# Experts fetch their own rows: a mixture-of-experts layer without a send stage and with an ordered return

**Trace summary.** How to read it: one execution, slowest core, us unless ns; L and a number is a source line. 1 busy time by engine, 2 the same in 40 slices (tenths; PEclk the granted TensorE clock), 3 DMA queues, 4 the chain that set the end, 5 groups by cost and what they waited for, 6 DMA issues and landing times. The chain is left out here.

```text
span 6496.2 us, 75470 instructions
## 1 busy us (share of the span) xinstructions
PE 4626.9 (71%) x19533; PEld 3217.3 (50%) x19533; DVE 3573.5 (55%) x11156; ACT 1709.5 (26%) x5806; POOL 2952.5 (45%) x3095
## 2 busy tenths in 40 slices
PE   2978878885493996775692778639567774877568
PEld 1645656664472443444351555437445553555355
DVE  8867757665144225555006777711157775777732
ACT  1921111110231110001111444313234443444312
POOL 3777747774203007771103766220357651766200
PEclk9989989995796997775896777659767776677659
DMA  2024444441562333331322444226434441434200
GB/s 84 19 81 119 118 99 118 118 118 30 169 207 70 147 142 113 105 105 29 105 68 68 128 116 118 46 76 201 136 117 124 116 100 59 127 110 113 44 9 20
DMA packets 302018, 649.05 MB, mean 100 GB/s; under 512 B 63289, under 2 KB 176314, under 8 KB 297978
## 3 DMA queue, kind: packets, MB, share of 16 engines
q0 software_dynamic: 144448, 384.05, 22.3%
q1 hardware_dynamic: 157242, 261.20, 11.7%
HBM read 512.22 MB, written 132.80 MB: 99 GB/s over the span
## 5 line engine op out<-in xcount | busy, mean ns | idle before, releaser
L1896 POOL DMA_INDIRECT gat_edges_got<-wide_table,gat_edges_index x1248 | 1208.9, 969 | 778.7 <-DVE gat_edges_index L1914 404.3
L2107 PE MATMUL gat_edges_agg<-gat_edges_got,gat_edges_hot 128*128 128x260 f32 x2496 | 1020.2, 555 | 350.4 <-DVE gat_edges_got L1978 251.7
L797 POOL DMA_INDIRECT sage_edges_got<-rows_table,sage_edges_index x832 | 790.0, 949 | 323.8 <-issue 251.0
L2107 PEld LDWEIGHTS gat_edges_agg<-gat_edges_got,gat_edges_hot 128*128 128x128 f32 x2496 | 608.5, 269 | 632.6 <-DVE gat_edges_got L1978 278.0
L2061 ACT ACTIVATE gat_edges_got<-gat_edges_got 128x64 f32<-128x64 f32 x3120 | 753.3, 334 | 0.1
L852 PE MATMUL sage_edges_agg<-sage_edges_got,sage_edges_hot 128*128 128x260 f32 x1664 | 536.5, 435 | 159.0 <-DVE sage_edges_hot L813 87.9
L797 POOL DMA_INDIRECT rel_edges_got<-related_table,rel_edges_index x416 | 393.9, 947 | 524.7 <-SPq L74 398.3
L1988 DVE TENSOR_TENSOR AGG<-AGG,gat_edges_agg 128x260 f32 x1248 | 529.3, 424 | 50.1 <-PE gat_edges_agg L2107 27.9
L852 PE MATMUL rel_edges_agg<-rel_edges_got,rel_edges_hot 128*128 128x256 f32 x832 | 342.0, 523 | 142.7 <-DVE rel_edges_hot L811 68.7
L852 PEld LDWEIGHTS sage_edges_agg<-sage_edges_got,sage_edges_hot 128*128 128x128 f32 x1664 | 292.2, 206 | 281.7 <-DVE sage_edges_hot L813 180.0
L839 DVE TENSOR_TENSOR AGG<-AGG,sage_edges_agg 128x260 f32 x832 | 349.4, 420 | 143.1 <-PE sage_edges_agg L852 137.9
(11 more groups left out here) (477 smaller groups left out, 7574.2 us busy)
## 6 DMA issues: line engine op xcount, KB each, us to landing
related_table<-rel_outs SPq DMA_DIRECT2D x25, 2048.0 KB, 6.3
gat_edges_cold<-cold_hot SPq DMA_DIRECT2D x78, 512.0 KB, 3.9
ffn_experts_w1s<-in_L_ffn_W_dram SPq DMA_DIRECT2D x64, 512.0 KB, 4.6
ffn_experts_w2s<-in_L_ffn_W_dram SPq DMA_DIRECT2D x64, 512.0 KB, 5.8
gat_edges_got<-wide_table,gat_edges_index POOLq DMA_INDIRECT x1248
ffn_experts_rows<-taken_rows SPq DMA_DIRECT2D x64, 256.0 KB, 2.7
made_rows<-ffn_experts_outs POOLq DMA_DIRECT2D x64, 256.0 KB, 5.3
sage_edges_got<-rows_table,sage_edges_index POOLq DMA_INDIRECT x832, 2.8
```

The source lines that it names most:

```text
L797: gp.indirect_dma_start(out=got[:, r, 0:D], out_offset=None, in_=table, in_offset=bass.IndirectOffsetOnAxis(ap=index[:, r:r + 1], axis=0)) ...
L1896: gp.indirect_dma_start(out=got[:, k, :], out_offset=None, in_=table, in_offset=bass.IndirectOffsetOnAxis(ap=index[:, k:k + 1], axis=0)).t ...
L2107: nc.tensor.matmul(agg[:, c % BANKS, 0:TW], hot[:, c % RING, :], rows_of(b, k), start=True, stop=True).then_inc(summed, 1)
```

**Timings so far.**

| what | value |
|---|---|
| median of three runs | 6506.86 us |
| the profiled execution's own time | 6497.76 us |
| its span, first to last instruction | 6496.2 us |
| mean granted TensorE clock | 0.79 of full speed |
| PE busy | 4626.9 us, 71% of the span |
| DVE busy | 3573.5 us, 55% |
| POOL busy | 2952.5 us, 45% |
| bytes moved by DMA | 649.05 MB, mean 100 GB/s |

**Reference program.**

```python
# ffn0: top 2 of 8 experts, softmax of the two logits as shares; gelu inside
y = y + y_e * w_full[..., e, None]
# ffn1: one expert per node with room for C = ceil(1.25 * T / 8) nodes each; relu inside
y_tok = ybuf[idx, pos_g] * (prb * kept)[:, None]
y = jnp.nan_to_num(y, nan=0.0, posinf=10000.0, neginf=-10000.0)
# ffn2: top 2 of 8 experts, both with weight 1; gelu inside
out = jnp.einsum('ted,te->td', y, mf)
```

**Modification.** The change takes out the stage `send_rows`, the table `taken` and the two gather stages, and does the following in their place.

- `normed_logits` takes a `table`; SP stores the rows of `m.XN` to it in five transfers of 640 KB, each when its five tiles are ready.
- The places stages get a `SlotSource`: instead of each node's row in the table, it finds for each row (slot) the node that sits there. DVE builds one-hot matrices over the 128 lanes and over the 64 (pair) or 32 (capacity) columns of slots, PE sums their products over 25 tiles and 2 or 1 choices into one PSUM tile, and DVE decodes it into `m.TOKEN` (which row of the table to read) and `m.TO` (which row of `made` to write: choice times 3200 plus node; empty slots get rows behind these). Each f32 matmul is two passes on PE.
- In the experts stages POOL gathers 128 rows for each indirect DMA straight into `rows`, and scatters each 128 results to `made` by `m.TO`. Gathers run three chunks ahead (two experts in the capacity layer). `turn` waits for the rows alone, the first matmul for the weights.
- In the capacity layer DVE scales each result tile and does the nan_to_num there, 10 operations on 128x256, before the scatter.
- One stage `add_made` takes the place of both gather stages: SP and ACT load `made` in order of nodes, 640 KB at a time (10 transfers in a pair layer, 5 in the capacity layer), and DVE adds each tile, times its share, to x.
- `place_edges` clears only the 75 padding rows of each choice in `made`; its zero buffer is now 75x256.

```diff
@@ place_edges
-        zeros = st.sb("zeros", [P, cleared_rows // P * D // 4])
+        zeros = st.sb("zeros", [NP - N, D])
-            for k in range(4):
-                sp.dma_start(cleared[k * quarter:(k + 1) * quarter, :].rearrange("(p t) d -> p (t d)", p=P), zeros[:, :]).then_inc(clearing, 16)
+            for k in range(2):
+                sp.dma_start(cleared[k * NP + N:(k + 1) * NP, :], zeros[:, :]).then_inc(clearing, 16)
@@ normed_logits, SP
+            if table is not None:
+                for g in range(NI):
+                    sp.wait_ge(normed.ready, (g + 1) * U)
+                    sp.dma_start(table[g * U * P:(g + 1) * U * P, :].rearrange("(t p) d -> p t d", p=P), m.XN[:, g * U:(g + 1) * U, :]).then_inc(stored, 16)
+                sp.wait_ge(stored, 16 * NI)
@@ new class SlotSource
+    def vector(self, v, me):
...
+        for k in range(self.choices):
+            me.step(v.tensor_tensor(self.there[:, k, :, :], m.iota[:, 0:columns].unsqueeze(1).broadcast_to([P, NT, columns]),
+                                    self.column[:, k, :].unsqueeze(2).broadcast_to([P, NT, columns]), ALU.is_equal))
+            for j, value in enumerate((self.value[:, k, :], m.SCALE[:, :] if self.scaled else None)[0:self.kinds]):
+                v.tensor_tensor(self.filled[:, k, :, j, :], self.there[:, k, :, :], value.unsqueeze(2).broadcast_to([P, NT, columns]),
+                                ALU.mult).then_inc(self.filled_in, 1)
+            v.tensor_tensor(self.lanes[:, k, :, :], m.iota[:, :].unsqueeze(1).broadcast_to([P, NT, P]),
+                            self.lane[:, k, :].unsqueeze(2).broadcast_to([P, NT, P]), ALU.is_equal).then_inc(self.lanes_in, 1)
+    def tensor(self, pe):
+        found = self.found[:, 0:self.kinds * self.columns]
+        for k in range(self.choices):
+            pe.wait_ge(self.filled_in, (k + 1) * self.kinds)
+            pe.wait_ge(self.lanes_in, k + 1)
+            for t in range(NT):
+                ins = self.nc.tensor.matmul(found, self.lanes[:, k, t, :], self.filled[:, k, t, :, :].rearrange("p j c -> p (j c)"),
+                                            start=(k == 0 and t == 0), stop=(k == self.choices - 1 and t == NT - 1))
@@ experts_by_chunk, SP and POOL (experts_with_room alike)
-                    sp.dma_start(rows[:, u, :, :], taken_rows[bass.ds(c * room, room), :].rearrange("(t p) d -> p t d", p=P)).then_inc(w_in[u], 16)
-                    gp.dma_start(made_rows[bass.ds(c * room, room), :].rearrange("(t p) d -> p t d", p=P), outs[:, u, :, :]).then_inc(stored[u], 16)
+            def gather(c):
+                for j in range(RT):
+                    n = c * RT + j
+                    gp.indirect_dma_start(out=rows[:, c % B, j, :], out_offset=None, in_=table,
+                                          in_offset=bass.IndirectOffsetOnAxis(ap=m.TOKEN[:, n:n + 1], axis=0)).then_inc(rows_in[c % B], 16)
+            def scatter(c):
+                for j in range(RT):
+                    n = c * RT + j
+                    gp.wait_ge(out_taken, YB + n + 1)
+                    gp.indirect_dma_start(out=made_rows, out_offset=bass.IndirectOffsetOnAxis(ap=m.TO[:, n:n + 1], axis=0),
+                                          in_=outs[:, c % B, j, :], in_offset=None).then_inc(stored[c % B], 16)
+            for c in range(B - 1):
+                gather(c)
+            for c in range(chunks):
+                if c + B - 1 < chunks:
+                    if c:
+                        gp.wait_ge(turned_in, c)
+                    gather(c + B - 1)
+                if c:
+                    scatter(c - 1)
@@ experts_by_chunk, PE and DVE
-                    pe.wait_ge(w_in[u], i * 64 + 64)
+                    pe.wait_ge(rows_in[u], i * (16 * RT) + 16 * RT)
...
                     pe.wait_ge(cols_in, c + 2)
+                    pe.wait_ge(w_in[u], i * 48 + 48)
...
-                    v.wait_ge(outs_free, c + 1)
+                    if turn is not None:
+                        v.wait_ge(stored[u], turn * (16 * RT) + 16 * RT)
@@ experts_with_room, DVE: the ten operations of one tile
+                ins = v.tensor_scalar(val[:, :], out[:, j % YB, 0:D], scale, None, ALU.mult)
+                me.step(ins)
+                v.sem_inc(out_taken)
+                me.count(v.tensor_scalar(there, val[:, :], 0.0, -FLT_MAX, ALU.min, ALU.max))
+                me.count(v.tensor_scalar(high[:, :], val[:, :], 0.0, FLT_MAX, ALU.max, ALU.min))
+                me.step(v.tensor_scalar(mask[:, :], val[:, :], -FLT_MAX, None, ALU.is_lt))
+                me.count(v.scalar_tensor_tensor(out=mask[:, :], in0=val[:, :], scalar=FLT_MAX, in1=mask[:, :], op0=ALU.is_gt, op1=ALU.subtract))
+                me.step(v.tensor_tensor(there, there, high[:, :], ALU.add))
...
@@ new stage add_made
+        order = [(k, g) for g in range(NI) for k in range(K)]
+        def load(eng, q):
+            for n, (k, g) in enumerate(order):
+                if n % QUEUES == q:
+                    eng.dma_start(got[:, k, g * U:(g + 1) * U, :],
+                                  rows[k * NP + g * U * P:k * NP + (g + 1) * U * P, :].rearrange("(t p) d -> p t d", p=P)).then_inc(got_in[n], 16)
...
+            for n, (k, g) in enumerate(order):
+                v.wait_ge(got_in[n], 16)
...
+                for t in range(g * U, (g + 1) * U):
+                    v.scalar_tensor_tensor(out=m.X[:, t, :], in0=got[:, k, t, :], scalar=factors[k][:, t:t + 1], in1=m.X[:, t, :],
+                                           op0=ALU.mult, op1=ALU.add).then_inc(used, 1)
```

More of the change, by code:

```diff
@@ L1575, in _, with gather, scatter @@
         def _(gp):
-            with gp.Fori(0, count // B) as i:
-                for u in range(B):
-                    e = i * B + u
-                    gp.wait_ge(out_taken, YB + e * RT + RT)
-                    gp.dma_start(made_rows[bass.ds(e * room, room), :].rearrange("(t p) d -> p t d", p=P), outs[:, u, :, :]).then_inc(stored[u], 16)
-                    gp.wait_ge(stored[u], i * 16 + 16)
-                    gp.sem_inc(outs_free)
+            def gather(e):
+                for j in range(RT):
+                    gp.indirect_dma_start(out=rows[:, e % B, j, :], out_offset=None, in_=table,
+                                          in_offset=bass.IndirectOffsetOnAxis(ap=m.TOKEN[:, e * RT + j:e * RT + j + 1], axis=0)).then_inc(rows_in[e % B], 16)
+            def scatter(e):
+                for j in range(RT):
+                    gp.wait_ge(outs_in, e * RT + j + 1)
+                    gp.indirect_dma_start(out=made_rows, out_offset=bass.IndirectOffsetOnAxis(ap=m.TO[:, e * RT + j:e * RT + j + 1], axis=0),
+                                          in_=outs[:, e % B, j, :], in_offset=None).then_inc(stored[e % B], 16)
+            for e in range(B):
+                gather(e)
+            for e in range(count):
+                if e + B < count:
+                    gp.wait_ge(turned_in, e + 1)
+                    gather(e + B)
+                scatter(e)
+            for u in range(B):
+                gp.wait_ge(stored[u], count // B * RT * 16)
         @block.tensor
@@ L1635, in _, with add_made @@
                     v.sem_inc(done)
-def gather_back(nc, m, name, rows):
-    LIMIT = 10000.0
+            experts(0, None)
+            with v.Fori(0, count // B - 1) as i:
+                me.loop(i, B * RT * 10)
+                experts(i * B + B, i)
+            me.end(count // B - 1)
+def add_made(nc, m, name, rows, factors):
+    QUEUES = 2
+    K = len(factors)
     with Stage(nc, name) as st:
-        got = st.sb("got", [P, 2, U, D])
-        val, mask, low = st.sb("val", [P, U, D]), st.sb("mask", [P, U, D]), st.sb("low", [P, U, D])
-        own, used = st.sem("own"), st.sem("used")
-        got_in = [st.sem(f"got_in{i}") for i in range(NI)]
+        got = st.sb("got", [P, K, NT, D])
+        used = st.sem("used")
+        got_in = [st.sem(f"got_in{n}") for n in range(K * NI)]
@@ L2365, in place_pairs @@
         own, counted, asked, summed = (st.sem(n) for n in ("own", "counted", "asked", "summed"))
+        slots = SlotSource(nc, m, st, 2, chunks * room // P)
         block = st.block()
@@ L2423, in _, with experts_by_chunk @@
                 me.step(v.tensor_tensor(rowf[:, :], rowf[:, :], real[:, :], ALU.mult))
-                me.step(v.tensor_copy(m.GET[:, k, :], rowf[:, :]))
-                me.step(v.tensor_scalar(pad[:, :], node[:, :], float(chunks * room + k * NP), None, ALU.add))
-                me.step(v.tensor_tensor(pad[:, :], pad[:, :], full[:, :], ALU.mult))
-                me.step(v.tensor_tensor(rowf[:, :], rowf[:, :], pad[:, :], ALU.add))
-                me.step(v.tensor_copy(m.PUT[:, k, :], rowf[:, :]))
-def send_rows(nc, m, name, places, taken_rows):
-    with Stage(nc, name) as st:
-        sent = st.sem("sent")
-        block = st.block()
-        @block.gpsimd
-        def _(gp):
-            for t in range(NT):
-                for place in places:
```

(11 more changed lines are left out.)

222 lines of the change are left out of this document (115 added, 107 removed).

**Outcome.** Change in run time: -3.6%.

The changed kernel takes 6271.3 us (median of four runs, 6263.4 to 6280.1), the kernel before 6505.5 in the same comparison: ratio 0.9641, 95% interval 0.9624 to 0.9658. That is 234 us less; forecast were 251, 6256 us, in a range of 6228 to 6312. The profiled executions have spans of 6265.4 and 6496.2 us, 230.8 apart.

A forecast was written before the change was run, and what follows sets the result against it. Stages don't overlap: POOL's issuing bounds send and pair-layer back, DVE ffn1's back, PE experts. Terms -174.9 + 62.1 - 134.8 + 0.8 - 4.2 = -251.0 us give 6246.8 on the profiled execution, 6256 as median; range 6228 to 6312.

The forecast's parts named there:

- Send, -174.9: Send stages of three layers: removing them saves their whole length, 69.4 + 69.4 + 36.1 us, as nothing else runs there.
- The table store at 0: Five 640 KB stores on SP's queue in each layer: costed at 0 as covered; 10.5 us in all without cover.
- Places, +62.1: Places stages: new one-hot work adds 23.0 us per pair layer and 16.1 in the capacity layer; between +56 and +83.
- two price rows: Places, PE's 64-column passes: priced from eight 128-column transposes, 0.246 us a pass at clock 0.50, 0.138 when warm.
- the all-slow case: Places in a pair layer: with all one-hot passes at the slow clock it costs 31.8 us instead of 23.0.
- Back, -134.8: Back stages: ordered loads and additions end at 30.1 us in pair layers, 18.0 in ffn1; between -142 and -118.
- Experts, start and end, +0.8: Experts stages: earlier transposes and scatter for store give -3.4 us in pair layers; ffn1's longer tail costs +4.2.
- Experts, middle, 0: Experts stages, per chunk: POOL's two gathers and two scatters take 5.6 us against PE's 8.5, so cost 0.
- the starved: Rival, experts stages: slow indirect DMAs beside DVE's steps make POOL need 10.9 us per chunk; +154, 6410; chance 0.07.
- the lost lead: Rival, experts stages: POOL's in-order queue falls two chunks behind, 12.6 us a chunk bare; +806, 7062; chance 0.03.
- place_edges, -4.2: place_edges: the zero fill shrinks to nothing, so the one 5.19 us scatter beside it no longer takes that long; -4.2 us.
- long ends: Rival: one-hot matmuls stay at slow clock (+21), back loads come one by one (+17), ffn1's tail +4; 6298; chance 0.10.

The follow-up runs named there:

- the warm handover: Changed kernel with 43 (ffn1: 27) unread PE products ahead of the one-hot stream, ending when its tiles are ready; 6249.5 us (0.9598).
- the one-queue run: Changed kernel with the back stages' ordered loads all issued on SP's queue, ACT's unused; 6268.9 us in one run.
- the first experiment: Changed kernel with its front half undone: send stages, PUT and big zero fill back, experts loading rows plainly; 6448.9 us (ratio to before 0.9904).
- the single edit: Changed kernel with the 128x4096 DVE memset back in place_edges, without the 8 MB of stores; 6266.9 us in one run.

**Why the prediction was right, and where it was off.**

The sum was right in part by luck: places and experts cost 12.9 and 9.2 us more than forecast, and back gave 8.7 us more, which hid a part of that.

**Send, -174.9:** right; the three lengths add up to 176.1 us in the profile of before, and undone it came back as 176.7 us. **The table store at 0:** right; in ffn0 the last store lands 4.6 us ahead of the last logits, and the gates begin 0.8 us after them in ffn1, as before.

**Places, +62.1:** measured +28.3, +18.0 and +28.7, 75.0 together, near the upper bound of 83. The step that failed: "the slow start costs 2.0 us, then the clock is up". It rested on the earlier trace rows, where PE left the low level during the first sixteen passes of 128x256 products (a clock of 0.50 until 1708 us, 0.90 in the us behind it). This stream never left it: 21.6 us for 15.8, and the warm handover shows that the clock was the reason. A clock of 0.50 through all of the one-hot products was one of the prediction's own signs of being wrong. Its two price rows were off the other way, 0.216 for 0.246 and 0.114 for 0.138 us a pass, which is why even the all-slow case did not reach its bound. DVE's 6.8 us per choice were 7.1.

**Back, -134.8:** measured -143.5, just beyond the lower bound of -142. First tiles after 5.8 us, forecast 5.9. What was mis-sized is the addition: the 0.484 us that a profile's line gives for one are not what one costs among others. Fifty behind one another last 0.475 to 0.485 us each, but within a group of five the next starts 0.40 us after the one before; so they overlap, and the fifty took 20.85 us, 0.417 each. DVE was late next, as said, and the one-queue run shows that DVE's start, not its rate, was all that the loads still set.

**Experts, start and end, +0.8:** measured +10.0. Two steps failed. The first is "POOL issues six gathers first, which delay nobody". In fact eight come before POOL's first wait, since the fourth chunk's two wait for nothing, and the early transposes won nothing: 18.2 us before the first product where it was 18.3, over all runs 16.4 to 18.2 where two profiles of before show 18.3 and 17.1. The DMA queues between first load and first product of ffn0 (packets, MB, share of the engines), after and, last line, before:

```profile
q1 hardware_dynamic: 3799, 4.12, 68.9%
q0 software_dynamic: 476, 1.30, 22.9%
...
q1 hardware_dynamic: 4733, 5.06, 92.5%
```

After, the gathers (q0, issued by POOL) moved 1.30 MB beside 4.12 MB of bases and weights; before, SP's queue (q1) brought these and the rows, 5.06 MB in all. So the weights shared the DMA engines with rows of later chunks, and the 1.9 us went there; this is argued from the bytes and not shown by a run of its own. The plain loads of the first experiment, which bring one chunk's rows ahead of the weights, do win them, but that run changes the issue by POOL too. The second is ffn1's start, costed at nothing: it lost 5.5 us, of which 3.1 came back with 2 of the 4 MB of weights out of the way of the rows; the rest stays open. The end of ffn1 was forecast at +4.2 and is +4.3 to the last step (279.1 for 274.8 us); a further 2.6 us lie between that step and the next stage (9.0 us, before 6.4), where no engine works once the last scatter is issued. In ffn1 this stretch was 6.4 us with scatters and plain loads of rows, and 8.6 with gathers and plain stores, so the scatter that I costed is not the reason. Over all layers it was 6.0 to 13 us, also where the last transfer was of the same kind; what fills it stays open.

**Experts, middle, 0:** right, 273.2 and 270.5 us from first product to last addition, before 272.6 and 272.2. Eight indirect DMAs a chunk made POOL the bound and six did not, so the starved and the lost lead fell by the paces that I gave against them. One premise of it was too narrow, that "only long single-input steps" hold up a gather: the longest of ffn0's, 1.43 to 1.47 us, lay beside a scalar_tensor_tensor of 128x512, which reads two tiles. On average a gather took 1.11 us in ffn0, beside DVE's mixing steps, and 0.97 in ffn2 without them, both hidden behind PE.

**place_edges, -4.2:** right in mechanism, 2.5 to 3.7 by the single edit. The scatter of 5.18 us ended only behind DVE's memset. The rule of the Trainium skill (page "SBUF — State Buffer", section "Who interferes with whom") agrees in kind; for this chip, though, the section frees instructions with at most one input, outside the two-port modes, from it. This memset has no input, and whether it ran in such a mode the trace does not show, so here the measurement decides.

The rivals: of "long ends" the slow clock came (12.9 of its 21 us) and most of ffn1's tail (6.9 of 8, with the stretch behind it); the loads one by one did not. Between the profiled executions the forecast is 20 us off, 12 in the touched stages and 8.6 in untouched ones; against the medians it is 15.

**What to carry to other kernels.**

A stage in which one engine issues transfers and all others stand still is worth its whole length: move its issues into a stage whose bound is another engine, and count issues per turn against that engine's pace: here six fitted into 8.5 us and eight did not. Price a short stream that follows idling at the low clock throughout, whatever a neighbouring stream did; here that gives 31.8 us in a pair layer, where 28.3 were measured and 23.0 forecast. At a stage's start, order loads by what the first product needs: here 2 MB moved behind the first weights brought it 8 us forward. And the duration of one addition is not the pace of many: 0.484 us alone, 0.417 behind one another.

**What the runs showed of the hardware.**

The granted clock depended on what went before the stream, not on the stream alone: the same 100 passes of 64 columns stayed at 0.50 for all of 21.6 us after idling, and at 1.00 for all of 11.5 us, across a gap of 0.33 us, when other products had brought PE there; 5.4 us of standstill lost it. Two queues were slower than one for ordered loads that a single engine consumes, by 1.4 to 1.8 us in the six back stages of two runs; that they split the engines over two loads is the likely reason, not a shown one. And an untouched stage of 764 us differed by 11.5 us between two executions of one kernel, more than most terms of the sum: PE was busy 11 us longer at a lower mean clock, and the other engines worked equally long.
